# A graph network on one core: set-up reordered, its tables of words made by GpSimd instead of VectorE

**Trace summary.** How to read it: one execution, slowest core, us unless ns; L and a number is a source line. 1 busy time by engine, 2 the same in 40 slices (tenths; PEclk the granted TensorE clock), 3 DMA queues, 4 the chain that set the end, 5 groups by cost and what they waited for, 6 DMA issues and landing times.

```text
span 966.7 us, 27297 instructions
## 1 busy us (share of the span) xinstructions
PE 782.1 (81%) x5970; PEld 583.7 (60%) x5975; DVE 700.6 (72%) x2326; ACT 375.4 (39%) x810; POOL 487.1 (50%) x609
## 2 busy tenths in 40 slices
PE   4687667788769999996189889989888888888877
PEld 3254333345449999995167667667666666655545
DVE  7899999977735544355167777776778878878885
ACT  5654678978930000023054444433433332222100
POOL 2135433320038200101677777777777777777772
PEclk9799999977869999998589999999999999999999
DMA  4133456974420000125922112211111222211113
GB/s 126 32 93 105 126 147 154 158 147 116 114 52 2 2 1 1 34 61 152 320 56 53 53 52 53 53 52 52 54 52 52 55 52 52 54 52 52 53 53 89
DMA packets 64859, 73.38 MB, mean 76 GB/s; under 512 B 12805, under 2 KB 53180, under 8 KB 64670
## 3 DMA queue, kind: packets, MB, share of 16 engines
q1 hardware_dynamic: 48366, 37.31, 15.2%
q0 software_dynamic: 16432, 35.29, 14.2%
HBM read 43.85 MB, written 8.22 MB: 54 GB/s over the span
## 4 chain that ended last, share of the span: by engine, by line
PE 38%; DVE 22%; issue 13%; DVEq 8%; DMA 8%; POOL 7%; ACT 3%; SPq 1%; POOLq 0%; ACTq 0%
PE ps L1207 16%; PE ps L1284 13%; POOL CT L665 7%; DVE ohbuf L825 5%; DVE CT L969 5%; DMA CT<-h_dram,src_col 5%; PE ps L1110 5%; DVE CT L972 3%; DVEq L972 3%; DVE u L825 3%; PE ps L1263 2%; DVEq L128 2%; DMA CT<-stage 2%; DVEq L969 2%; DVE ohbuf L820 2%
## 5 line engine op out<-in xcount | busy, mean ns | idle before, releaser
L665 POOL DMA_INDIRECT CT<-h_dram,src_col x391 | 370.2, 947 | 125.6 <-issue 104.3
L1284 PE MATMUL ps<-CT 128*128 128x256 f32 x1180 | 302.5, 405 | 64.0 <-DVE CT L969 33.0
L1284 PEld LDWEIGHTS ps<-CT 128*128 128x128 f32 x1180 | 203.1, 191 | 157.6 <-issue 140.9
L972 DVE SCALAR_TENSOR_TENSOR CT<-ps,dlP,CT 128x256 f32<-128x256 f32 x580 | 279.7, 482 | 4.4
L969 DVE COPY CT<-CT 128x128 f32 x590 | 147.8, 250 | 123.9 <-PE ps L1284 61.9
L1444 ACT COPY CT<-ps 128x256 f32<-128x256 f32 x200 | 77.7, 388 | 305.3 <-PE ps L1284 302.0
L1110 PE MATMUL ps<-ohbuf 128*128 128x400 bf16 x395 | 105.4, 377 | 36.6 <-DVE ohbuf L825 17.0
L1207 PE MATMUL ps<-u,CT 128*128 128x192 bf16 x1250 | 105.0, 247 | 1.5 <-DVEq L934 0.9
L1207 PEld LDWEIGHTS ps<-u,CT 128*128 128x128 bf16 x1250 | 103.0, 98 | 2.8 <-DVEq L898 1.2
L1382 ACT CAST stage<-ps 128x800 bf16<-128x800 f32 x100 | 82.3, 823 | 52.1 <-PE ps L1110 48.1
L1263 PE MATMUL ps<-CT 128*128 x800 | 95.8, 278 | 6.8 <-ACT CT L1444 4.6
(11 more groups left out here) (187 smaller groups left out, 663.0 us busy)
## 6 DMA issues: line engine op xcount, KB each, us to landing
CT<-stage SPq DMA_DIRECT2D x200, 100.0 KB, 3.3
u<-types_dram POOLq DMA_DIRECT2D x49, 128.0 KB, 3.5
CT<-h_dram,src_col POOLq DMA_INDIRECT x391, 2.5
coef_dram<-coef_out POOLq DMA_DIRECT2D x49, 64.0 KB, 3.7
CT<-coef_dram SPq DMA_DIRECT2D x1, 3048.0 KB, 12.8
out<-CT SPq DMA_DIRECT2D x4, 256.0 KB
ohbuf<-x SPq DMA_DIRECT2D x3, 320.0 KB, 4.4
x_dram<-ohbuf SPq DMA_DIRECT2D x3, 320.0 KB, 2.4
```

The source lines that it names most:

```text
L665: pool.indirect_dma_start(out=gring[:, (j + 1) % GRING, :], out_offset=None, in_=h2_dram, in_offset=bass.IndirectOffsetOnAxis(ap=src_col[: ...
L972: dve.scalar_tensor_tensor(kpair[:, u, :, :], nodes.unsqueeze(1).broadcast_to([P, BASES, WIN]), dl, coef_flat[:, ds(tiles * -BASES + NT * ...
L1284: pe.matmul(ps[:, ds(summed.place(counts[u][0], RING), 1), 0:WIN * BASES], gpair[:, u, :], kpair[:, u, :, :].rearrange("p b d -> p (b d)") ...
```

**Starting point.**

| what | value |
|---|---|
| time, median of 3 | 964.46 us |
| the profiled execution's span | 966.7 us |
| busy over the span: PE, DVE, ACT, POOL | 782.1, 700.6, 375.4, 487.1 us |
| instructions | 27297 |

**Task.**

```python
edge_index = jnp.stack([src, dst])
h = jnp.maximum(_layernorm(x, axis=-1), 0.0)
x = x + _L0_gnn_ref(h, edge_index, ...)    # 3 rounds over the graph:
#   cur = segment_sum(cur[col] * edge_weight[:, None], row); acc = acc + cur
h = jnp.maximum(_layernorm(x, axis=-1), 0.0)
x = x + _L1_gnn_ref(h, ..., edge_weight1, src, dst, edge_type_64)
#   msg = h_all[src, etypes] * norm; agg = segment_sum(msg, dst); 64 edge types, 16 bases
```

**Change tried.** SyncE starts the largest transfer of `dst` before it waits for GpSimd's memsets, and loads the types ahead of the weights of the edges. TensorE sums the steps chunk by chunk, as VectorE makes them, and turns `af` before them. VectorE works on the integers of `src` only after the slots' tiles are listed (`onT`), and ScalarE casts all five fields. The packed words and the ends of windows are made by GpSimd, in f32 and step by step, ahead of its first loads of types; VectorE's eight instructions for them are gone. `sixth`, `iota_f` and `ws_p` are new f32 rows of 590 elements, `even_i` a new row of integers, `WHOLE` is 3 x 2^22 (adding and subtracting it rounds to whole numbers), and `steps_made` is a new semaphore. Changes of constants and of buffers are left out of this diff:

```diff
@@ -439,23 +441,29 @@
         @block.sync
         def _(sp):
-            sp.wait_ge(pool_c, 6)
             full = TC - 1
             rest = NT - 1 - full * P
-            def load_rows(row, flat, signal):
+            def load_full(row, flat, signal):
                 sp.dma_start(row[:, 0:full, :], tiles_view(flat, 0, full)).then_inc(signal, 16)
+            def load_rest(row, flat, signal):
                 sp.dma_start(row[0:rest, full, :],
                              flat[full * P * P:(NT - 1) * P].rearrange("(t e) -> t e", e=P)).then_inc(signal, 16)
                 sp.dma_start(row[rest:rest + 1, full, 0:TAIL],
                              flat[(NT - 1) * P:E].rearrange("(t e) -> t e", t=1)).then_inc(signal, 16)
-            load_rows(dst_i, dst, ld_dst)
-            load_rows(src_i, src, ld_src)
+            load_full(dst_i, dst, ld_dst)
+            sp.wait_ge(pool_c, 6)
+            load_rest(dst_i, dst, ld_dst)
+            load_full(src_i, src, ld_src)
+            load_rest(src_i, src, ld_src)
             sp.dma_start(x_sb[:, 0:NG - 1, :], x[0:(NG - 1) * P].rearrange("(g p) f -> p g f", p=P)).then_inc(ld_x, 16)
             sp.dma_start(x_sb[0:N - (NG - 1) * P, NG - 1, :], x[(NG - 1) * P:N]).then_inc(ld_x, 16)
-            load_rows(norm_f, norm, ld_norm)
-            load_rows(type_i, etype, ld_type)
+            load_full(type_i, etype, ld_type)
+            load_rest(type_i, etype, ld_type)
+            load_full(norm_f, norm, ld_norm)
+            load_rest(norm_f, norm, ld_norm)
             sp.dma_start(win_sb[:], W_in).then_inc(ld_par, 16)
             sp.dma_start(bin_sb[:], b_in.unsqueeze(0).broadcast_to([P, HID])).then_inc(ld_par, 16)
             for h in range(2):
...
@@ -570,6 +578,37 @@
                 pool.memset(weights[:, 0, u:u + 1], float(1 << (BANK_BITS * (u % HU) if u % HU < HU - 1 else LAST_SHIFT))).then_inc(pool_c, 1)
                 pool.memset(weights[:, 1, u:u + 1], float(1 << BASE + U - 2) if u == U - 1 else -float(1 << BASE + max(u - 1, 0))).then_inc(pool_c, 1)
+            pool.wait_ge(pool_c, PC0 + 2 * U)
+            pool.tensor_copy(iota_f[0:1, :], iota_i[0:1, :]).then_inc(pool_c, 1)
+            pool.wait_ge(tables_in, 1)
+            worked = [PC0 + 2 * U + 1]
+            def step_b(ins, wait=True):
+                worked[0] += 1
+                ins.then_inc(pool_c, 1)
+                if wait:
+                    pool.wait_ge(pool_c, worked[0])
+            of_turn = lambda row: row[0:1, :].rearrange("p (c u) -> p c u", u=U)
+            halves_of = lambda row: row[0:1, :].rearrange("p (n k) -> p n k", k=HU)
+            step_b(pool.tensor_copy(ws_p[0:1, :], ts_s[0:1, :]))
+            step_b(pool.tensor_tensor(ws_p[0:1, :], iota_f[0:1, :], ws_p[0:1, :], ALU.subtract))
+            step_b(pool.tensor_scalar(sixth[0:1, :], ws_p[0:1, :], -(CRING - 1) / 2, 1.0 / CRING, ALU.add, ALU.mult))
+            step_b(pool.tensor_scalar(sixth[0:1, :], sixth[0:1, :], WHOLE, None, ALU.add))
+            step_b(pool.tensor_scalar(banked[0:1, :], sixth[0:1, :], -WHOLE, float(-CRING), ALU.add, ALU.mult))
+            step_b(pool.tensor_tensor(banked[0:1, :], banked[0:1, :], ws_p[0:1, :], ALU.add))
+            step_b(pool.tensor_tensor(of_turn(banked), of_turn(banked), weights[:, 0].unsqueeze(1).broadcast_to([1, TURNS, U]),
+                                      ALU.mult))
+            step_b(pool.tensor_scalar(words[0:1, :], halves_of(ws_p)[:, :, HU - 1], float(1 << FREE_SHIFT),
+                                      None, ALU.mult))
+            for u in range(HU):
+                step_b(pool.tensor_tensor(words[0:1, :], words[0:1, :], halves_of(banked)[:, :, u], ALU.add))
+            step_b(pool.tensor_single_scalar(tab_count[:, :, 0:2], words[0:1, :].rearrange("p (c i) -> p c i", i=2),
+                                             float(CRING << FREE_SHIFT), ALU.add), False)
+            step_b(pool.tensor_single_scalar(tab_end[:], end_f[0:1, 1:].rearrange("p (w k) -> p w k", k=2)[:, :, 1], 1.0, ALU.add))
+            pool.sem_inc(counts_made, 1)
             def load_types(c, b):
                 lo = c * (CCH * P)
                 span = slice(lo, lo + CCH * P) if isinstance(c, int) else ds(lo, CCH * P)
...
@@ -702,23 +741,14 @@
             step(dve.tensor_tensor(af[:], wf[:], tidx[:], ALU.add))
             step(dve.memset(af[0:1, 0:1], 0.0))
             step(dve.memset(wf[0:1, 0:1], float(FAR)))
+            dve.sem_inc(steps_made, 1)
             for c in range(TC):
-                step(dve.tensor_scalar(stepM[:, c, :], iota_s[:], af[:, c:c + 1], None, ALU.is_ge), False)
-                step(dve.tensor_scalar(endM[:, c, :], iota_s[:, 0:NW], wf[:, c:c + 1], None, ALU.is_ge), False)
-            dve.wait_ge(dve_c, count[0])
-            dve.sem_inc(tables_in, 1)
+                dve.tensor_scalar(stepM[:, c, :], iota_s[:], af[:, c:c + 1], None, ALU.is_ge).then_inc(steps_made, 1)
+                dve.tensor_scalar(endM[:, c, :], iota_s[:, 0:NW], wf[:, c:c + 1], None, ALU.is_ge).then_inc(steps_made, 1)
+            dve.tensor_single_scalar(w16_i[:], dst_i[:], 0xFFFF - (WIN - 1), ALU.bitwise_and).then_inc(ints_made, 1)
             dve.tensor_single_scalar(dl_i[:], dst_i[:], WIN - 1, ALU.bitwise_and).then_inc(ints_made, 1)
-            dve.tensor_single_scalar(w16_i[:], dst_i[:], 0xFFFF - (WIN - 1), ALU.bitwise_and).then_inc(ints_made, 1)
-            dve.wait_ge(ld_src, 16 * 3)
-            step(dve.tensor_scalar(hi_i[:], src_i[:], float(DIV), None, ALU.mult))
-            step(dve.tensor_single_scalar(hi_i[:], hi_i[:], DIV_SHIFT, ALU.arith_shift_right))
-            step(dve.scalar_tensor_tensor(lo_i[:], hi_i[:], float(-LO), src_i[:], ALU.mult, ALU.add))
-            step(dve.tensor_single_scalar(odd_i[:], lo_i[:], 1, ALU.bitwise_and))
-            dve.sem_inc(ints_made, 1)
-            step(dve.tensor_copy(fields[:, 2], hi_i[:]), False)
-            step(dve.tensor_tensor(fields[:, 3], lo_i[:], odd_i[:], ALU.subtract), False)
             dve.wait_ge(pe_setup, 1)
             for h in range(2):
...
@@ -726,28 +756,21 @@
             step(dve.memset(end_f[:, 0:1], -1.0), False)
             step(dve.tensor_tensor(end_f[:, 1:], ps[:, 2, 0:NW], iota_s[:, 0:NW], ALU.add), False)
             dve.wait_ge(dve_c, count[0])
+            dve.sem_inc(tables_in, 1)
             for c in range(TC):
                 step(dve.tensor_scalar(onT[:, c, :], ts_s[:], tidx[:, c:c + 1], None, ALU.is_equal), False)
             dve.wait_ge(dve_c, count[0])
             dve.sem_inc(tables_in, 1)
+            dve.wait_ge(ld_src, 16 * 3)
+            step(dve.tensor_scalar(hi_i[:], src_i[:], float(DIV), None, ALU.mult))
+            step(dve.tensor_single_scalar(hi_i[:], hi_i[:], DIV_SHIFT, ALU.arith_shift_right))
+            dve.sem_inc(ints_made, 1)
+            step(dve.scalar_tensor_tensor(lo_i[:], hi_i[:], float(-LO), src_i[:], ALU.mult, ALU.add))
+            dve.tensor_single_scalar(even_i[:], lo_i[:], 0xFFFE, ALU.bitwise_and).then_inc(ints_made, 1)
+            dve.tensor_single_scalar(odd_i[:], lo_i[:], 1, ALU.bitwise_and).then_inc(ints_made, 1)
             step(dve.tensor_copy(ts_last[0:1, :], ts_s[0:1, :].rearrange("p (c u) -> p c u", u=U)[:, :, U - 1]), False)
             step(dve.tensor_tensor(ws_s[:], iota_s[:], ts_s[:], ALU.subtract))
             dve.sem_inc(slots_listed, 1)
-            turn = lambda row: row[0:1, :].rearrange("p (c u) -> p c u", u=U)
-            halves_of = lambda row: row[0:1, :].rearrange("p (n k) -> p n k", k=HU)
-            dve.wait_ge(pool_c, PC0 + 2 * U)
-            step(dve.tensor_scalar(sixth_i[0:1, :], ws_s[0:1, :], float(SIXTH), None, ALU.mult))
-            step(dve.tensor_single_scalar(sixth_i[0:1, :], sixth_i[0:1, :], SIXTH_SHIFT, ALU.arith_shift_right))
-            step(dve.scalar_tensor_tensor(bank_s[0:1, :], sixth_i[0:1, :], float(-CRING), ws_s[0:1, :], ALU.mult, ALU.add))
-            step(dve.tensor_tensor(turn(banked), turn(bank_s), weights[:, 0].unsqueeze(1).broadcast_to([1, TURNS, U]),
-                                   ALU.mult))
-            step(dve.tensor_reduce(words[0:1, :], halves_of(banked), AX.X, ALU.add))
-            step(dve.scalar_tensor_tensor(words[0:1, :], halves_of(ws_s)[:, :, HU - 1], float(1 << FREE_SHIFT), words[0:1, :],
-                                          ALU.mult, ALU.add))
-            step(dve.tensor_single_scalar(tab_count[:, :, 0:2], words[0:1, :].rearrange("p (c i) -> p c i", i=2),
-                                          float(CRING << FREE_SHIFT), ALU.add), False)
-            step(dve.tensor_single_scalar(tab_end[:], end_f[0:1, 1:].rearrange("p (w k) -> p w k", k=2)[:, :, 1], 1.0, ALU.add))
-            dve.sem_inc(counts_made, 1)
             pairs_of = lambda b: ps[:, b:b + 2, 0:HALF]
...
@@ -1000,19 +1023,19 @@
         def _(pe):
             pe.wait_ge(pool_c, PC0)
-            pe.wait_ge(tables_in, 1)
-            for h in range(2):
-                for c in range(TC):
```

(38 more changed lines are left out.)

**Effect.** New time over old: 1.0058, so slower.

The changed kernel took 970.91 us (median of 6 runs, 968.47 to 972.57), the kernel before 965.57 us in 6 runs of the same comparison. The ratio is 1.0058, with a 95% interval of 1.0041 to 1.0075: slower by 0.58%. The profiled executions have spans of 970.2 and 966.7 us, at a granted TensorE clock of 0.942 and 0.943, so the mean clock explains nothing. Within the set-up it does differ: from 14 to 20 us the granted clock was 0.71 to 0.72 in the changed kernel and 1.00 before. But VectorE waited there for no result of TensorE. (The first runs of the kernel before alone gave 964.46 us, and 28 runs beside the experiments 966.09 us; each ratio is taken against the runs made with it.)

The account below looks back on a forecast made before the run. VectorE bounds the count phase; its 3.7 us won are lost waiting for types held behind GpSimd's 12.7 us chain, so everything comes about 2.6 us later: 966.8 us, 8 times in 10 between 964.0 and 969.0 us.

Parts of the forecast that it names:

- VectorE's start is passed on to the end: Count phase: VectorE is busy over 90% of nearly every slice to 190 us, so early or late one-hots pass on almost whole.
- the wait for types: VectorE's first turn: the 3.7 us won are lost waiting for types landing at about 26.7 us; everything behind about 2.6 us later.
- the sum of GpSimd's chain: GpSimd, set-up: words take 12.7 us, from about 11.0 to 23.7 us; a load lands 3.0 us after issue, about 26.7 us.
- that the two engines work side by side: Set-up: without the eight small instructions, VectorE's first one-hot, at 22.46 us, could start at about 18.7 us despite GpSimd's added work.
- what the new order gains: Set-up: sums chunk by chunk and src integers moved behind let the first read of the sums (11.62 us) start about 1.9 us earlier.
- The other side: GpSimd's steps take some 9 us, types land by 23 us, count phase starts up to 2 us earlier: 962.5 us.

**Why the prediction was right in direction and half the size.**

**The main cause.** The forecast was 966.8 us, 2.3 us over the 964.46 us measured first for the kernel before. The change made the kernel slower by 0.58% (5.6 us by the ratio, 5.3 us by the medians) because GpSimd now makes the packed words and window ends in the set-up. With these instructions put back on VectorE and all else of the change kept, the kernel took 967.0 us, 0.8 us over before by the ratio and within its uncertainty; with them on GpSimd 970.9. The chain costs in two ways. It ends at 25.21 us and only then does GpSimd ask for the first block of types, at 25.90 us instead of 18.10; and while it runs, many of VectorE's own instructions take two to four times as long. The two overlap and aren't a sum. In the changed kernel the late load sets the start: VectorE, slowed as it was, still waited 2.34 us for it. With the chain started 4.08 us later VectorE ran at full speed from the sums to its first one-hot, yet its third block of one-hots came 3.71 us later still, as the loads went out 3.80 us later. The slowing shows once the load is early: with the first blocks of types cast earlier and loaded by SyncE, the kernel stayed 2.7 us over before.

**Right: VectorE's start is passed on to the end.** The prediction said that whatever the one-hots lose early comes out at the end almost whole. The start of VectorE's third block of one-hots (at 26.86 us before) and the time, both against the kernel before:

| kernel | that block | time, by the ratio |
|---|---|---|
| changed kernel, words back on VectorE | +0.81 us | +0.8 us |
| changed kernel, types cast earlier and first loaded by SyncE | +2.74 us | +2.7 us |
| kernel before, idle work on GpSimd | +3.41 us | +3.6 us |
| changed kernel | +4.97 us | +5.6 us |
| changed kernel, GpSimd's chain started 4.08 us later | +8.68 us | +8.0 us |

(The right column is the ratio less 1, times 966 us.) By the medians, the 930 us behind give back or add no more than the intervals, 1.3 to 1.4 us either way for the first three and 1.7 for the last two. The reason given, that VectorE is busy to 190 us, is borne out that far: a block that began at 191.41 us before was 5.29 us late in the changed kernel. The one-hots go on to 264 us, though, and from 190 us on VectorE waits for TensorE (15.1 us in all before); there the single profiled executions move by up to 4.4 us either way, and only the medians speak for the rest.

**Right in kind: the wait for types.** The forecast was that the time won on VectorE would end in its wait for the first block. VectorE did wait for it, but in the changed kernel it had won nothing by then: its first one-hot came 2.53 us late. With the chain of words started later, VectorE came 2.63 us before the old kernel to its first one-hot and then stood 9.57 us for types.

**Wrong: the sum of GpSimd's chain.** This is the step that the missing time comes from, since VectorE waited for what it gives. The prediction had the types land at 26.7 us, 2.6 us after VectorE used them before; they were used at 29.00, 4.96 us after. The 2.3 us between: the chain began at 11.85 us, not at 11.0 (0.85), ran 13.4 us, not 12.7 (0.7), and the first load went out 0.69 us after its end, which had been put at nothing; from issue to use it was 3.10 us for 3.0 (0.1). The late beginning is the late sums: without GpSimd's early copy of iota they were read 0.64 us sooner. The chain's instructions took 12.3 us in all; the rest of the 13.4 are gaps of about 0.08 us between them. The 0.7 us ahead of the first load stood there also in the kernel with the later chain, whose store of the types had gone out at 17.17 us, 12 us ahead, so they are GpSimd's own.

**Wrong: that the two engines work side by side.** The second step that failed is the 3.7 us to be won on VectorE, with the first one-hot at 18.7 us; it started at 24.99. With the chain held back until VectorE had the integers of src it started at 19.83, so 5.16 of these 6.3 us are GpSimd's work beside VectorE, which the prediction had put at nothing. From the end of its reads of the sums to the list of slots, the same eleven instructions took 9.66 us beside GpSimd's chain (11.88 to 21.54) and 4.40 us without it (11.88 to 16.28), 5.26 us apart. GpSimd's early copy of iota cost another 0.5 us: a VectorE cast of four elements took 0.65 us beside it and 0.15 without. In the kernel before, idle instructions of GpSimd on one partition were enough to stretch four comparisons from 1.23 to 3.64 us. No row of the old set-up showed this price, since GpSimd did no arithmetic there while VectorE worked. But the trace of before shows it at 283 us, beside the very GpSimd instruction whose 1.35 us (from 283.12 us) the prediction took for the chain: a VectorE `tensor_tensor` took 1.54 us there. Four us later, beside GpSimd's short additions, it took 0.49.

```profile
283.28 1.54 DVE L897 TENSOR_TENSOR u<-stage,u 128x320 bf16<-128x320 f32 x1
...
287.06 0.49 DVE L897 TENSOR_TENSOR u<-stage,u 128x320 bf16<-128x320 f32 x1
```

The Trainium skill, "SBUF — State Buffer", section "Who interferes with whom", says that VectorE in a two-port mode and GpSimd shut each other out of a shared pair of ports for a whole instruction, and that ScalarE waits for nobody. The traces agree in part; which mode the comparisons ran in, no row names. The four took 0.81, 1.39, 0.85 and 0.84 us, each begun within 0.04 us of a GpSimd instruction. The first three GpSimd instructions took 0.67, 1.22 and 0.68 us, and each comparison ended just behind its neighbour, as by that rule. But the fourth ended while its neighbour, of 1.95 us, was still running, and so did the next VectorE instruction, at its full speed (0.43 us). That GpSimd instruction took 1.73 us in the kernel before with idle work and in the kernel with the later chain, where VectorE had partly or wholly other work beside it, so the traces don't show how much of its length is waiting. ScalarE's casts stayed at 0.62 us.

```profile
L761 DVE TENSOR_SCALAR CT<-CT x4: 808/846/1386, 11.9 to 14.7; 128x590 bf16<-128x590 int16 x4
```

**Partly wrong: what the new order gains.** The first read of the sums was forecast 1.9 us earlier. It was 1.65 us earlier with the words on VectorE, and 1.01 with GpSimd's early copy in the way. Yet with the words on VectorE the first one-hot came 0.81 us later than before: working on the integers of src used to fill VectorE's wait for the sums, and now stands behind them.

**The other side.** The way to a faster kernel, with types landing by 23 us, needed a GpSimd chain of some 9 us; it took 13.4, and 13.1 in the kernel that ran it later.

**What to carry to other kernels.**

Before giving small work to an idle engine, ask what stands behind it in that engine's queue: 13.4 us of tiny instructions ahead of one load moved the start of a whole phase, though nobody waited for their results. Work on GpSimd isn't free for VectorE even on one partition; price it by what VectorE does meanwhile, here 9.66 us for 4.40 us of work, and look for a place in the old trace where the two engines already work side by side. Two costs that overlap aren't added up: ask which wait ends last. Moving instructions out of a wait that they filled gains nothing: the 1.65 us won on the sums came out as 0.81 us lost at the first one-hot.

**What was not expected of the hardware.**

An instruction of GpSimd over one partition slowed VectorE instructions over 128, even one of four elements (0.65 us instead of 0.15). Not all instructions suffered alike: the comparisons (int16 to bf16, 0.31 us apiece alone, 0.91 beside it) and the integer masks over 512 elements (0.42 alone, 1.33 and 1.57 beside it) did most. The form alone doesn't decide: another `tensor_scalar` of 128x512 integers took its usual 0.43 us beside GpSimd's work. The subtraction of two int16 rows stayed at 0.45 us and the reads from PSUM at their old length, though these ran beside the shorter GpSimd instructions at the chain's end:

```profile
21.09 0.45 DVE L772 TENSOR_TENSOR CT<-CT 128x590 int16<-128x590 int16 x1
...
21.68 0.77 DVE L781 SCALAR_TENSOR_TENSOR dlP<-CT,ps 128x590 f32<-128x590 int16 x1
```

GpSimd itself lost little, as far as the traces show. In the kernel with the later chain VectorE stood idle from 23.14 us on, and the second half of the chain, from the product with `weights` to its end, took 5.9 us; beside VectorE it took 6.1. How long the first half takes with VectorE idle was not measured.
